# A new timetable for the side work of an attention step: rounding, linear layer, statistics

**Trace summary.** How to read it: one execution, slowest core, us unless ns; L and a number is a source line. 1 busy time by engine, 2 the same in 40 slices (tenths; PEclk the granted TensorE clock), 3 DMA queues, 4 the chain that set the end, 5 groups by cost and what they waited for, 6 DMA issues and landing times.

```text
span 418.5 us, 8150 instructions
## 1 busy us (share of the span) xinstructions
PE 369.9 (88%) x2869; PEld 192.6 (46%) x2869; DVE 321.0 (77%) x536; ACT 250.1 (60%) x497; POOL 226.1 (54%) x406
## 2 busy tenths in 40 slices
PE   8934998999989999899989998999899999987652
PEld 5612444445544554455445543554455445542322
DVE  3356876667798888978797889788987798768485
ACT  1230066776776778667857786677666676668400
POOL 9700033734477648764776467845786438546313
PEclk9985589999999999999999999999999999999956
DMA  8167437514741375236632754167404710001000
GB/s 239 34 150 204 125 76 183 126 52 109 177 97 53 86 184 129 60 80 133 121 79 68 176 116 103 53 151 152 106 27 116 184 33 28 3 4 51 2 25 25
DMA packets 31704, 40.99 MB, mean 98 GB/s; under 512 B 4128, under 2 KB 28064, under 8 KB 29504
## 3 DMA queue, kind: packets, MB, share of 16 engines
q1 hardware_dynamic: 30832, 39.69, 39.1%
q10 hardware_dynamic: 832, 0.79, 0.8%
HBM read 25.40 MB, written 14.68 MB: 96 GB/s over the span
## 4 chain that ended last, share of the span: by engine, by line
PE 51%; DVE 23%; POOL 7%; issue 6%; DMA 5%; ACT 5%; ACTq 1%; POOLq 0%; SPq 0%; DVEq 0%
PE sq_ps L575 11%; PE o_ps L625 11%; DVE neg_max L897 10%; PE sk_ps L600 10%; PE sq_ps L579 4%; PE misc L517 4%; DMA q_stack<-maxT 3%; POOL r_odd L1275 2%; PE misc L474 2%; PE misc L549 2%; ACT x L758 2%; DVE t_q L1011 1%; POOL r_odd L1271 1%; PE misc L540 1%; DMA k_rows<-e_parts 1%
## 5 line engine op out<-in xcount | busy, mean ns | idle before, releaser
L897 DVE TENSOR_REDUCE neg_max<-sq_ps 128x2 f32<-128x1024 f32 (+2 forms) x192 | 195.1, 1038 | 54.9 <-PE sq_ps L579 53.6
L795 ACT ACTIVATE probs<-sk_ps 128x512 f32<-128x512 f32 x320 | 183.3, 595 | 68.3 <-PE sk_ps L600 64.7
L575 PE MATMUL sq_ps<-k_stack,q_stack 72*128 72x512 bf16 (+3 forms) x512 | 118.9, 313 | 9.4 <-DVE neg_max L897 7.3
L600 PE MATMUL sk_ps<-q_stack,k_stack 128*128 128x512 bf16 (+3 forms) x512 | 116.2, 302 | 7.9 <-ACT probs L795 4.9
L1207 POOL TENSOR_SCALAR_AFFINE_SELECT probs<-probs 128x512 f32<-128x512 f32 x64 | 43.0, 671 | 95.0 <-ACT probs L795 95.0
L625 PE MATMUL o_ps<-probs,v_aug 128*32 128x512 f32 (+3 forms) x1024 | 88.4, 441 | 3.3 <-POOL probs L1220 3.0
L579 PE MATMUL sq_ps<-neg_mask,ident_bf 128*128 128x128 bf16 (+2 forms) x352 | 88.8, 252 | 0.0
L575 PEld LDWEIGHTS sq_ps<-k_stack,q_stack 72*128 72x128 bf16 x512 | 46.9, 100 | 73.6 <-DVE neg_max L897 28.9
L600 PEld LDWEIGHTS sk_ps<-q_stack,k_stack 128*128 128x128 bf16 x512 | 42.5, 98 | 49.5 <-ACT probs L795 19.1
L1157 POOL TENSOR_SCALAR max_parts<-neg_max 128x16 bf16<-128x16 f32 x32 | 6.6, 205 | 61.2 <-DVE neg_max L897 61.2
L579 PEld LDWEIGHTS sq_ps<-neg_mask,ident_bf 128*128 128x128 bf16 x352 | 35.6, 101 | 5.6 <-issue 0.3
(11 more groups left out here) (159 smaller groups left out, 432.2 us busy)
## 6 DMA issues: line engine op xcount, KB each, us to landing
k_stack<-k_rows SPq DMA_DIRECT2D x15, 576.0 KB
q_stack<-q_rows SPq DMA_DIRECT2D x45, 192.0 KB
k_rows<-c_parts SPq DMA_DIRECT2D x24, 192.0 KB, 3.3
k_rows<-e_parts SPq DMA_DIRECT2D x21, 192.0 KB, 3.2
xT<-in_xT_dram SPq DMA_DIRECT2D x8, 256.0 KB, 2.7
x_res<-in_x_dram SPq DMA_DIRECT2D x8, 256.0 KB, 2.9
out_dram<-out_sb SPq DMA_DIRECT2D x7, 256.0 KB, 3.7
probs<-in_downT_dram SPq DMA_DIRECT2D x3, 512.0 KB, 5.9
```

The source lines that it names most:

```text
L575: pe.matmul(bank[:, i * width:(i + 1) * width], q[0:STACK, h, qb * P:(qb + 1) * P], k[0:STACK, h, 0:width], start=(i == 0), stop=False, sk ...
L600: mm = pe.matmul(ps_t[:, col:col + T - kb * P], k[:, h, kb * P:(kb + 1) * P], q[:, h, kb * P:T], start=True, stop=True, skip_group_check=True)
L795: nc.scalar.activation(probs[g % 2][:, s // 2, half:half + T], sk_ps[s % 2][:], ACT.Exp, scale=SCALE).then_inc(exp_ready, 1)
L897: nc.vector.tensor_reduce(dst, src, AX.X, ALU.max, negate=True).then_inc(sq_taken, 1)
```

**Old kernel.**

| what | value |
| --- | --- |
| time, median of 3 runs | 421.23 us (418.25 to 421.7) |
| time of the profiled execution | 420.0 us |
| span of the profiled execution | 418.5 us |
| TensorE (PE) busy | 369.9 us, 88% of the span |
| VectorE (DVE) busy | 321.0 us, 77% |
| ScalarE (ACT) busy | 250.1 us, 60% |
| GpSimd (POOL) busy | 226.1 us, 54% |
| granted TensorE clock, whole span | 0.946 of full speed |
| steady steps: length of one | 43.9 us at a granted clock of 1.00 |

**Reference program.**

```python
x = layernorm(x + attention(x))      # causal; q and k have a plain and a rotary half
x = layernorm(x + linear(quantise(x)))
# attention: q, k, v = (x @ W_down) @ W_up per head; softmax(q k^T * scale, causal) v; then @ Wc
# quantise, per block of 32 numbers of a row:
scales = maximum(max(abs(block)) / 7.5, 1e-30)
q = nearest_on_grid(block / scales, FP6_E2M3)     # round to a 6-bit float
xd = q * scales                                   # the linear weight is quantised in the same way
out = xd @ wd.T + bias
```

**Patch.** The slots of the side work are dealt out anew; the arithmetic stays. The order on the bank `misc` goes from the first list to the second. The five rounding passes move from the fourth group, where GpSimd did two of them (`r_odd`), to the first group of the next step, all on VectorE. The transposes of `xq` move to the second group and the linear layer to the fourth; the projection `projC` moves to the third, `projE` to an earlier slot of the first. The statistics of both layer norms are taken two blocks at a time in two slots and combined in a third. The first layer norm's scaling and the start of quantising come three slots later, and the output is normalised at the start of the next step and stored a step later. The last step's batches keep a schedule of their own.

```diff
 def misc_uses(b):
-    uses = [(0, 1, "xqT"), (0, 3, "mT"), (0, 5, "ffn"),
-            (0, 7, "projE"), (0, 10, "oT"),
-            (1, 1, "yT"), (1, 3, "mT"), (1, 5, "attn"), (1, 7, "projC"),
-            (2, 1, "projR"), (2, 3, "mT"),
-            (2, 10, "oT"), (3, 3, "mT"), (3, 6, "v")]
+    uses = [(0, 1, "projE"), (0, 3, "mT"), (0, 10, "oT"),
+            (1, 1, "yT"), (1, 3, "mT"), (1, 5, "attn"), (1, 7, "xqT"),
+            (2, 1, "projC"), (2, 4, "mT"), (2, 6, "projR"), (2, 10, "oT"),
+            (3, 1, "ffn"), (3, 3, "mT"), (3, 6, "v")]
     if b == NB - 1:
         uses += [(3, 6, "xqT"), (3, 9, "ffn")]
...
+def output_batch(b, g):
+    if g == 0 and 0 <= b - 3 < NB - 3:
+        return b - 3
+    return {(NB - 1, 3): NB - 3, (NB, 1): NB - 2}.get((b, g))
...
 # SyncE
-                    if g == 2 and is_batch(b - 2):
-                        sp.wait_ge(out_ready, b - 1)
...
+                    if g == 1 and 0 <= b - 3 < NB - 2:
+                        store(b - 3)
...
 # ScalarE
-                        if (g, s) == (2, 2) and is_later(b + 2):
+                        if (g, s) == (2, 8) and is_later(b + 2):
                             act.wait_ge(bank_ready["projR"], b + 3)
...
-                        if (g, s) == (1, 8) and is_later(b + 2):
+                        if (g, s) == (2, 2) and is_later(b + 2):
                             act.wait_ge(bank_ready["projC"], b + 3)
...
-                        if g == 1 and s < TB and is_batch(b - 2):
-                            t = s
+                        f = output_batch(b, g)
+                        t = s - (SLOTS - TB if g == 3 else 0)
+                        if f is not None and 0 <= t < TB:
...
-                        if g == 2 and s < TB and is_inner(b - 1):
-                            t = s
+                        if g == 2 and 3 <= s < 3 + TB and is_inner(b - 1):
+                            t = s - 3
...
-                        f = ffn_batch(b, g, s, (0, 2), (NB - 1, 3, 7))
+                        f = ffn_batch(b, g, s, (1, 8), (NB - 1, 3, 7))
...
 # VectorE
+                        if g == 0 and 0 <= b - 2 < NB - 2:
+                            f = b - 2
+                            if s == 0:
+                                dve.wait_ge(magic_ready, 2 * (f + 1))
+                                nc.vector.tensor_tensor(r_odd[:], t_q[:], c_odd[:], ALU.add) \
+                                  .then_inc(odd_sum_ready, 1)
+                            if s == 4:
+                                nc.vector.tensor_tensor(r_even[:], t_q[:], c_even[:], ALU.add) \
+                                  .then_inc(even_sum_ready, 1)
+                            if s == 6:
+                                dve.wait_ge(odd_sum_ready, f + 1)
+                                nc.vector.tensor_tensor(r_odd[:], r_odd[:], c_odd[:], ALU.subtract) \
+                                  .then_inc(odd_rounded, 1)
+                            if s == 8:
+                                dve.wait_ge(even_sum_ready, f + 1)
+                                nc.vector.tensor_tensor(r_even[:], r_even[:], c_even[:], ALU.subtract) \
+                                  .then_inc(even_rounded, 1)
+                            if s == 9:
+                                dve.wait_ge(even_rounded, f + 1)
+                                dve.wait_ge(odd_rounded, f + 1)
+                                nc.vector.tensor_tensor(t_q[:], r_even[:], r_odd[:], ALU.min).then_inc(q_ready, 1)
-                        f = ffn_batch(b, g, s, (0, 6), (NB - 1, 3, 10))
+                        f = ffn_batch(b, g, s, (3, 2), (NB - 1, 3, 10))
...
+                            if f == NB - 2:
+                                dve.wait_ge(out_ready, f)
...
-                        f = ffn_batch(b, g, s, (0, 7), (NB - 1, 3, 10))
+                        for blocks, at in (((0, 1), 4), ((2, 3), 5)):
+                            f = ffn_batch(b, g, s, (3, at), (NB - 1, 3, 10))
+                            if f is not None:
+                                dve.wait_ge(bank_taken["ffn"], f + 1)
+                                ln_sums(1, r2, blocks)
+                        f = ffn_batch(b, g, s, (3, 6), (NB - 1, 3, 10))
                         if f is not None:
-                            dve.wait_ge(bank_taken["ffn"], f + 1)
-                            ln_statistics(1, r2, f)
+                            ln_combine(1, f)
...
                             if (g, s) == (1, 7):
                                 dve.wait_ge(bank_taken["attn"], b)
-                                ln_statistics(0, r1, b - 1)
-                            if (g, s) == (2, 4):
+                                ln_sums(0, r1, (0, 1))
+                            if (g, s) == (1, 8):
+                                ln_sums(0, r1, (2, 3))
+                            if (g, s) == (1, 9):
+                                ln_combine(0, b - 1)
+                            if (g, s) == (2, 7):
                                 dve.wait_ge(x1_ready, b)
...
-                            if (g, s) == (2, 9):
+                            if (g, s) == ((2, 10) if b == NB - 1 else (3, 8)):
                                 dve.wait_ge(pow2_ready, b)
                                 nc.vector.tensor_scalar(c_even[:], pow2[:], 1.0, MAGIC, ALU.max, ALU.mult) \
...
 # GpSimd
-                        if (g, s) == (1, 9) and is_inner(b - 1):
+                        if (g, s) == (2, 0) and is_inner(b - 1):
                             pool.wait_ge(ln_mean_var[0], b)
                             settle(pool, settled)
                             scale_and_shift(0, b)
...
-                            if (g, s) == (3, 0) and b < NB - 1:
-                                pool.wait_ge(magic_ready, 2 * b)
-                                nc.gpsimd.tensor_tensor(r_odd[:], t_q[:], c_odd[:], ALU.add) \
-                                  .then_inc(odd_sum_ready, 1)
-                            if (g, s) == (3, 2) and b < NB - 1:
-                                pool.wait_ge(odd_sum_ready, b)
-                                nc.gpsimd.tensor_tensor(r_odd[:], r_odd[:], c_odd[:], ALU.subtract) \
-                                  .then_inc(odd_rounded, 1)
...
+                        if (g, s) == (0, 10) and 0 <= b - 2 < NB - 2:
+                            f = b - 2
+                            pool.wait_ge(q_ready, f + 1)
+                            reached(pool, bank_ready["xqT"], f)
+                            nc.gpsimd.tensor_tensor(
...
```

More of the change, by code:

```diff
@@ L81, in ffn_batch, with is_last_inner @@
     return None
+def output_batch(b, g):
+    if g == 0 and 0 <= b - 3 < NB - 3:
+        return b - 3
+    return {(NB - 1, 3): NB - 3, (NB, 1): NB - 2}.get((b, g))
+def is_last_inner(b, g, s):
+    return b == NB - 1 and g == 3 and s >= 6
 def is_batch(b):
@@ L105, in is_group, with use_count, use_happens @@
     return not isinstance(n, int) or 0 <= n < NB * GROUPS
-def use_count(what, b, g):
+def use_count(what, b, g, s):
     n = GROUPS * b + g
     return {"projC": b + 3, "projE": b + 3, "projR": b + 3, "v": b + 2,
-            "yT": b, "attn": b, "xqT": b - 1 + (g == 3), "ffn": b - 1 + (g == 3), "mT": n + 2, "oT": 2 * b + g // 2}[what]
-def use_happens(what, b, g):
+            "yT": b, "attn": b, "xqT": b - 1 + is_last_inner(b, g, s), "ffn": b - 1 + is_last_inner(b, g, s), "mT": n + 2, "oT": 2 * b + g // 2}[what]
+def use_happens(what, b, g, s):
     n = GROUPS * b + g
@@ L124, in use_happens @@
         return is_next(b + 1)
-    return is_inner(b - (2 if what in ("xqT", "ffn") and g < 3 else 1))
+    return is_inner(b - (2 if what in ("xqT", "ffn") and not is_last_inner(b, g, s) else 1))
 def use_before(b, i):
@@ L138, in use_before @@
             i = len(uses) - 1
-        g, _, what = uses[i]
-        if use_happens(what, b, g):
-            return what, use_count(what, b, g)
+        g, s, what = uses[i]
+        if use_happens(what, b, g, s):
+            return what, use_count(what, b, g, s)
 def reached(eng, sem, count):
@@ L401, in place_half, with store @@
                 place_heads(par, HALF * half, HALF * (half + 1), half_placed[half])
+            def store(f):
+                sp.wait_ge(out_ready, f + 1)
+                settle(sp, settled)
+                sp.dma_start(out[f].rearrange("(a p) c -> p a c", p=P), out_sb[:]).then_inc(out_stored, 16)
             def step(b, par):
@@ L432, in step @@
                         write_plain(b + 2, par)
-                    if g == 2 and is_batch(b - 2):
-                        sp.wait_ge(out_ready, b - 1)
[L435 to L439, removed]
+                    if g == 1 and 0 <= b - 3 < NB - 2:
+                        store(b - 3)
+                    if g == 3 and 0 <= b - 3 < NB - 2:
+                        sp.wait_ge(out_stored, 16 * (b - 2))
                         sp.sem_inc(out_free, 1)
+                    if g == 3 and b == NB:
+                        store(NB - 2)
             sp.sem_inc(out_free, 1)
```

(67 more changed lines are left out.)

**Effect.** The edit cost 7.8% of the run time.

The changed kernel takes 452.48 us (451.28 to 453.61, 4 runs) against 419.74 us for the kernel before on the same chip: ratio 1.0778, 95% interval 1.0709 to 1.0847. It is slower by some 33 us, beyond the range that was forecast. Executions of one kernel can lie over 1.5% apart; where they do, the median of the faster ones is given too, and these are compared.

What follows compares the result with a forecast made beforehand. The gain was bounded by TensorE's idle time, 43.90 - 42.15 = 1.75 us a step, with VectorE nearly filling the first and fourth groups. About 0.7 us over six steps gave 421.2 - 4.2 = 417.0 us, range 409.5 to 424.

Steps and rivals of the forecast that it cites:

- gain of 4.2 us in the steady steps: Steady part: about 0.7 us a step of TensorE's idle time comes back over six steps, 4.2 to 5 us.
- nearly full in the first group: First group: with the rounding there, VectorE has about 10.7 us of work against 8.42 before; the group takes 11.00 us.
- "less than half": Steady step: of TensorE's idle 1.75 us, less than half comes back, about 0.7 us a step.
- The strongest way to the other side: Rounding holds TensorE's scores 0.5 us a step in the first group, end loses 3 us: 427 us; slower by over 1%: 0.21.
- The end: Last inner step: normalising and quantising begin three slots later, about 1 us a slot; 1 us taken off for it.
- The wait of 0.6 us before the transposes of `xq`: Last inner step of the kernel before: the transposes of `xq` already waited 0.6 us for VectorE.

**Why the prediction was wrong.**

The forecast was 417 us in a range of 409.5 to 424, from a gain of 4.2 us in the steady steps, and the kernel took 452.48.

**Main cause.** The first layer norm and the quantising were put three slots later, into the last four slots of the third group, where VectorE also owes TensorE the last row maxima and the division `y`. VectorE runs in order, so the passes hold those up, and in the new order the linear layer and the parts of the rotary keys wait at the head of the fourth group for what comes behind them. With norm and quantising alone put back into their old slots the kernel took 433.31 us, and its four full steps 176.93 us, against 189.03 in the changed kernel and 176.33 before: 19.2 of the 32.7 us. The other way round, norm and quantising put late in the kernel before, with nothing else changed, cost 12.7 us (430.59 us). With the norm put back and the quantising left late the four steps took 184.59 us: of their 12.1 us, 7.7 hang on the place of the quantising passes and 4.4 on the norm. For the whole time the executions of that kernel, 438.21 to 445.85 us, lie too far apart to split it.

**What held.** TensorE's work in a step stayed the same, 42.51 us against 42.15. VectorE was to be nearly full in the first group with the rounding there: from the copy of the row maxima in the first group to that in the second it worked 9.78 of 10.45 us.

**The step that failed** is the gain: "less than half" of TensorE's idle time of 1.75 us a step was to come back. It went up to 4.0 us. The sum weighed the first and the fourth group, by the busy time of TensorE and VectorE in each, and never the third. It priced the three slots' delay of norm and quantising in the last inner step only, at 1 us, and in the steady steps at nothing, without a reason. But the delay is in every step, where it cost 3.0 us in the new order, and this isn't seen in sums by group: VectorE's work in a step grew by only 1.1 us (38.77 against 37.69). The cost lies in the order of the instructions, 6 us in one piece on VectorE between two tiles of row maxima and the division, at a turn where the change had just put two more consumers of VectorE's results.

**The strongest way to the other side** had the direction right, slower, at 427 us, but put the loss into the first group, where the rounding was to hold TensorE for 0.5 us a step, and at the end. The rounding does hold it: with the five passes cut to 32 of 512 columns the stretch from the copy of the row maxima in the first group to that in the second went from 10.45 to 9.45 us, 1.0 us in each of six steps. On balance, though, it did not make the steps longer: with norm and quantising put back and the rounding left in its new place the four full steps took 176.93 us, 0.6 more than before.

**The end** was mis-sized. It was to cost 1 us, which the sum does not even contain, as its 4.2 us are six steps at 0.7 us; the stretch from the last inner step's second group to the end went from 50.88 to 60.37 us. The wait of 0.6 us before the transposes of `xq` became one of 3.9 us before the linear layer, which now stands behind the division, and that behind all rounding passes. From the end of this wait to the last transposes of the attention output (`o_sb`) it then took 13.4 us, against 6.2 in the kernel before. Putting norm and quantising back in that step alone brought only 2.5 to 3.0 us (449.97 us), so it isn't their lateness that costs most there.

**What stays open.** Of the 12.2 us of span that remain with norm and quantising put back in all steps, 6.4 us lie at the end. There that trace shows TensorE waiting 3.5 us for the division, 13.4 us from this wait to the last transposes as in the changed kernel, and the granted clock at 0.75 against 0.82. VectorE also waits 6.5 us for the output of the batch before, but the chain of waits does not pass through it. Another 4.8 us lie in the first two steps, most of it between the second group and the third (14.9 and 14.8 us, against 11.6 in the kernel before), where TensorE waits up to 2.7 us, against 1.3, for the row maxima to be placed by DMA. Neither was tested by a run, so these causes are read from the traces and not shown.

**What to carry to other kernels.**

Sums of busy time by group tell what an engine could do, not when its results are due. Before moving work to a later slot, list what other engines await from that engine in the slots just behind, and what the same change moves there. Where closing one wait changes nothing, as with the linear layer put four slots later (453.33 us), look for lateness that comes from further up and finds another way out: follow the chain of waits back to the engine on which it lies unbroken.

**What the runs showed of the hardware.**

The same pass, `t_q` with two operands from SBUF on 128x512, took 1.44 us in the steady step of the changed kernel, from 222.13 us, while GpSimd's `e_sin` ran from 221.75 to 223.02 us, and 0.69 us in the last inner step, at 406.70 us, where GpSimd stood idle. 0.75 us of that pass thus go with GpSimd's work beside it. In the kernel before it was the other one that grew: there `t_q` and GpSimd's `e_rot` both began at 207.77 us, `t_q` took 0.68 us, and `e_rot` 1.80 us, against 1.27 us where VectorE had no pass with two operands from SBUF beside it (at 226.76 us of the changed kernel). The Trainium skill, page "SBUF — State Buffer", section "Who interferes with whom", says that a VectorE instruction with two SBUF inputs contends with a GpSimd instruction that reads SBUF. Both traces agree.

Waits of TensorE can cost more than their length. In the start of the changed kernel TensorE waited 2.88 us for a DMA at 67.5 us, and the granted clock, 1.00 until 70 us, was 0.66 from 70 to 80 us, a mean of the two levels 1.2 and 2.4 GHz; the kernel before waited 1.26 us at that place and kept 1.00. The two matmuls of one projection took 2.02 us at 73.7 us of the changed kernel and 1.08 us at 72.9 us of the kernel before. From 80 to 85 us the clock was at 1.00 again. The Trainium skill, page "TensorE: Matmul & The Clock Gate", section "Part 1: The HAM clock gate", says that "the default state is throttled, and activity releases the throttle". The fall behind the wait and the return agree with it.
